# Order of work on four engines: offsets and priorities in the list scheduler of a two-layer recurrent, attention and expert kernel

**Profile.** The page is one execution under the profiler, slowest core; times in us unless marked ns, Lnnn a source line. Parts: engine busy times, 40 slices in busy tenths (PEclk is TensorE's granted clock), DMA queues, the critical chain, the costliest instruction groups (busy, mean ns, idle before and its releaser), DMA issues.

```text
span 909.7 us, 20686 instructions
## 1 busy us (share of the span) xinstructions
PE 711.9 (78%) x7337; PEld 531.2 (58%) x7351; DVE 633.5 (70%) x1521; ACT 506.1 (56%) x901; POOL 393.1 (43%) x470
## 2 busy tenths in 40 slices
PE   3788787689899875898998869876996689698830
PEld 1555564457676643575666547753775467598830
DVE  4686775598879674978786759647675699276645
ACT  2544654375676743665767456654666375587711
POOL 7452632570535053606240544019201537368880
PEclk9899998799999996999999879999999699899975
DMA  7700000000000000000000000000000445222104
GB/s 189 198 1 1 1 1 1 1 1 3 1 2 3 1 1 3 1 2 1 2 2 1 1 1 2 2 1 1 2 1 1 116 150 174 63 71 71 62 39 144
DMA packets 43839, 30.03 MB, mean 33 GB/s; under 512 B 7650, under 2 KB 41692, under 8 KB 43484
## 3 DMA queue, kind: packets, MB, share of 16 engines
q1 hardware_dynamic: 39932, 23.17, 8.8%
q0 software_dynamic: 2560, 5.25, 1.5%
q10 hardware_dynamic: 1248, 0.28, 0.2%
HBM read 18.98 MB, written 9.44 MB: 31 GB/s over the span
## 4 chain that ended last, share of the span: by engine, by line
PE 44%; DVE 19%; POOL 14%; issue 12%; ACT 9%; DMA 1%; DVEq 0%; POOLq 0%; ACTq 0%; SPq 0%
PE psM L793 19%; PE psO L878 5%; ACT arena L1160 5%; PE psT L836 4%; PE psS L863 4%; POOL arena L1844 3%; POOL arena L1847 3%; DVE arena L1490 3%; PE psS L827 3%; POOL yt_scratch L1870 3%; DVE PR L1378 3%; POOL RS L1823 2%; ACT L1160 2%; PE psO L793 2%; DVE arena L1477 2%
## 5 line engine op out<-in xcount | busy, mean ns | idle before, releaser
L793 PE MATMUL psM<-arena 128*128 128x128 f32 (+7 forms) x1168 | 274.9, 379 | 47.9 <-DVE arena L1490 28.9
L793 PEld LDWEIGHTS psM<-arena 128*128 128x128 f32 (+5 forms) x1168 | 159.9, 194 | 103.9 <-DVE arena L1490 43.5
L1160 ACT ACTIVATE arena<-psT 128x512 f32<-128x512 f32 (+3 forms) x296 | 149.4, 530 | 119.8 <-PE psT L836 38.7
L1160 ACT ACTIVATE arena<-psM 128x512 f32<-128x512 f32 (+2 forms) x168 | 88.5, 542 | 126.0 <-PE psM L793 124.9
L1822 POOL TENSOR_SCALAR RS<-MV 128x2 f32<-128x2 f32 x56 | 13.0, 232 | 288.6 <-DVE MV L1526 200.0
L1372 DVE TENSOR_REDUCE MX<-psS 128x4 f32<-128x512 f32 (+1 forms) x160 | 102.7, 683 | 42.5 <-PE psS L863 22.4
L1844 POOL TENSOR_TENSOR arena<-arena,powm 128x8 f32<-128x8 f32 x64 | 111.1, 1736 | 5.3
L1160 ACT ACTIVATE PR<-PR 128x512 f32<-128x512 f32 x160 | 95.0, 627 | 17.7 <-DVE PR L1378 17.4
L1378 DVE TENSOR_TENSOR PR<-psS,MX 128x512 f32<-128x512 f32 x160 | 102.3, 681 | 0.0
L836 PE MATMUL psT<-ident,PR 128*128 128x128 f32 x640 | 92.1, 279 | 12.0 <-ACT PR L1160 8.2
L836 PEld LDWEIGHTS psT<-ident,PR 128*128 128x128 f32 x640 | 71.5, 142 | 36.7 <-issue 23.5
(11 more groups left out here) (198 smaller groups left out, 1162.9 us busy)
## 6 DMA issues: line engine op xcount, KB each, us to landing
arena<-in_L_ffn_w SPq DMA_DIRECT2D x50, 128.0 KB, 2.5
xg_scratch<-zeros SPq DMA_DIRECT2D x12, 256.0 KB, 3.7
arena<-xg_scratch SPq DMA_DIRECT2D x12, 256.0 KB, 2.8
arena<-yt_scratch SPq DMA_DIRECT2D x4, 512.0 KB, 5.4
arena<-in_L_ffn_wqkv SPq DMA_DIRECT2D x2, 768.0 KB, 4.6
arena<-in_L_ffn_ln_g SPq DMA_DIRECT2D x1, 1024.0 KB, 7.0
arena<-in_L_ffn_ln_b SPq DMA_DIRECT2D x1, 1024.0 KB, 10.0
out<-arena SPq DMA_DIRECT2D x4, 256.0 KB, 2.2
```

What stands on the lines that cost most here:

```text
L793: return nc.tensor.matmul(o, lhsT, rhs, start=start, stop=stop)
L1160: return nc.scalar.activation(o, i, f, **kw)
```

**Timings so far.**

- time, median of 3 executions: 916.9 us (916.38 to 917.66)
- time of the profiled execution: 911.62 us
- span of the profiled execution: 909.7 us, granted PE clock 0.929 of full speed
- PE busy: 711.9 us (78%)
- DVE busy: 633.5 us (70%)
- ACT busy: 506.1 us (56%)
- POOL busy: 393.1 us (43%)
- chain that ended last: PE 44%, DVE 19%, POOL 14%, issue 12%, ACT 9%

**Task.**

```python
xn = layernorm(x)
s = recurrence(xn, Wa, ba, Wb, bb, Wc, bc, Wd, bd, Wy, by)   # scan over time, 32 states
g = silu(local_attention_ffn(xn, ...))                      # 2 layers: 8 heads of 64, window 64,
                                                            # rotary with xpos, then LN, gelu-gated FFN (341)
x = x + s * g
xn = layernorm(x)
s = causal_attention(xn, Wq, Wk, Wv, Wo, bo)                # 16 heads of 8, per batch of 256 tokens
g = silu(sparse_experts(xn, ...))                           # top 2 of 16 experts, SwiGLU 128-256-128, LN each
return x + s * g
```

**Patch.** Two tables are added to the scheduler, both keyed by section, piece and engine. KEPT_FOR shifts the start by which a piece is compared with the others: a positive number ranks the piece earlier than it can start, so that its engine is kept free for it, and a negative number ranks it later, so that it lets others go first. The piece's real start in the model is unchanged. URGENT is added to the work behind a piece, which decides between pieces that can start within 0.05 us of each other. Beside that, routing step 13 counts at least 45 us of work behind it, and with it every routing step before. No piece is added, taken away or resized, and the waits that each piece carries are the same in kind.

```diff
--- before.py
+++ after.py
@@ -126,6 +126,49 @@
          "O": ("V", "bP")}
 FREED_BY = {"x": "ACT", "qk": "DVE", "x1T": "ACT"}
 SLACK, NEVER = 0.05, 1e9
+
+PLACED, SENDING = 13, 45.0
+
+
+KEPT_FOR = {
+    "FIRST": {
+        (('E', 0, 0, 2), 'ACT'): -0.3, (('oT', 1, 1), 'ACT'): 2.0, (('qkT', 0, 5), 'ACT'): 1.0,
+        (('O', 1, 0, 0), 'DVE'): 2.0, (('scale', 0, 4), 'DVE'): -2.5, (('hT', 1, 1), 'PE'): -1.0,
+        (('v', 1, 1), 'PE'): 0.2,
+    },
+    "BODY": {
+        (('T', 0, 1, 1), 'ACT'): -2.5, (('bT', 1, 0, 0), 'ACT'): 0.2, (('oT', 1, 2), 'ACT'): -1.0,
+        (('O', 0, 1, 3), 'DVE'): 0.5, (('qk', 1, 3), 'DVE'): -2.5, (('scale', 1, 4), 'DVE'): 1.0,
+        (('w1', 1, 0, 1), 'DVE'): 0.2, (('V', 0, 0, 3), 'PE'): 2.0, (('V', 1, 0, 1), 'PE'): 0.2,
+        (('bO', 0), 'PE'): -1.0, (('hT', 0, 1), 'PE'): 1.0, (('qkT', 0, 4), 'PE'): 0.5,
+        (('qkT', 0, 5), 'PE'): 1.0, (('sh', 0, 0), 'PE'): 1.0, (('v', 0, 0), 'PE'): -0.3,
+    },
+    "TAIL": {
+        (('E', 0, 0, 3), 'ACT'): -0.3, (('E', 1, 1, 0), 'ACT'): 2.0, (('bT', 0, 1, 2), 'ACT'): -2.5,
+        (('bT', 1, 0, 0), 'ACT'): 1.0, (('oT', 1, 0), 'ACT'): 1.0, (('O', 1, 1, 0), 'DVE'): 1.0,
+        (('bN', 0, 1), 'DVE'): -1.0, (('w2', 0, 0), 'DVE'): 2.0, (('T', 1, 1, 0), 'PE'): 0.5,
+        (('bS', 0, 1, 1), 'PE'): -2.5, (('bT', 1, 0, 3), 'PE'): 0.2, (('bT', 1, 2, 2), 'PE'): -2.5,
+        (('bv', 1), 'PE'): 0.5, (('v', 1, 1), 'PE'): 0.2,
+    },
+    "LAST": {
+        (('bE', 1, 0, 2), 'ACT'): -0.3, (('route', 20), 'DVE'): -2.5,
+    },
+}
+URGENT = {
+    "FIRST": {
+        (('T', 1, 1, 1), 'PE'): -5, (('qk', 1, 3), 'PE'): -5,
+    },
+    "BODY": {
+        (('scale', 1, 5), 'DVE'): -40, (('bS', 1, 0, 0), 'PE'): -15, (('bS', 1, 0, 1), 'PE'): 40,
+        (('qk', 1, 6), 'PE'): -40, (('x', 1, 0), 'PE'): 40,
+    },
+    "TAIL": {
+        (('T', 1, 1, 1), 'ACT'): 5, (('oT', 1, 1), 'PE'): 15, (('w1', 0, 0, 0), 'PE'): 40,
+    },
+    "LAST": {
+        (('bE', 0, 1, 0), 'ACT'): -40,
+    },
+}
 PACE = 12.5
 EXPERT_LOAD = 3.6
 B_QUADS, B_UNITS, ROUTE_STEPS = 3, 12, 25
@@ -251,6 +294,9 @@
 
 
     after = section_items(head, rest, attn, final)
+    name = {(True, True, False): "FIRST", (True, True, True): "BODY", (False, True, True): "TAIL",
+            (False, False, True): "LAST"}.get((head, rest, attn))
+    kept, urgent = KEPT_FOR.get(name, {}), URGENT.get(name, {})
     length = {(i, e): duration(i, e) for i in after for e, _ in PARTS[i[0]]}
     before, followers, behind = {}, {p: [] for p in length}, {}
     for i, parts in after.items():
@@ -263,6 +309,8 @@
     def work_behind(p):
         if p not in behind:
             behind[p] = length[p] + HANDOVER + max([work_behind(q) for q in followers[p]], default=0)
+            if p[0] == ("route", PLACED):
+                behind[p] = max(behind[p], length[p] + SENDING)
         return behind[p]
 
     done, order, free_at = {}, {e: [] for e in ENGINE_NAMES}, dict.fromkeys(ENGINE_NAMES, 0.0)
@@ -344,10 +392,10 @@
 
     left = list(length)
     while left:
-        can = [(start(p), p) for p in left if all(q in done for q in before[p])]
-        t0, first = min(can, key=lambda c: c[0])
-        t, p = min((c for c in can if c[1][1] == first[1] and c[0] <= t0 + SLACK),
-                   key=lambda c: -work_behind(c[1]))
+        can = [(t, p, t - kept.get(p, 0)) for p in left if all(q in done for q in before[p]) for t in (start(p),)]
+        _, first, t0 = min(can, key=lambda c: c[2])
+        t, p, _ = min((c for c in can if c[1][1] == first[1] and c[2] <= t0 + SLACK),
+                      key=lambda c: -work_behind(c[1]) - urgent.get(c[1], 0))
         left.remove(p)
         free_at[p[1]] = done[p] = t + length[p]
         order[p[1]].append(p[0])
```

**Effect.** The edit saved 3.4% of the run time.

The changed kernel takes 885.06 us, the kernel before 917.15 us in the runs beside it: a ratio of 0.966, 95% interval 0.9639 to 0.9681. The profiled executions took 885.32 and 911.62 us. That one of before was on the quick side of its timed runs, so the two traces, with spans of 909.7 and 883.1 us, hold 26.6 us of the 32 us.

The account below looks back on a forecast made before the run. The prediction took no engine as full, the bound being PE's waits for pieces following one another across engines. From 916.9 us it took 11 for idle time and 1 for routing: 905 us, 8 times in 10 between 892 and 920.

Parts of the forecast that it names:

- the sign: Whole kernel: faster by over 0.2%, chance 0.70; within 0.2%, 0.11; slower by over 0.2%, 0.19.
- FIRST: Section FIRST: an order better suited to real durations takes about 3 us of PE's idle time.
- The mis-sized term: FIRST, both BODY passes, TAIL: a tenth of PE's 109.3 us idle goes, 3, 3 each and 2, together 11 us.
- Routing: Start of LAST: urgent routing lets GpSimd's 32 sends start sooner, but attention waits for it; 1 us counted.
- its first step: Routing in LAST: GpSimd's sends start some 5 us sooner and end near 778 us.
- The other side: Engines kept free idle, attention in LAST ends later: 2 us lost in each of five, 3 more; 930 us, half 923; slower 0.19.

**Why the prediction was wrong: the sign was right, the size about a third.**

**The main cause.** The change lets PE stand idle less while its work stays the same: over FIRST, the two passes of BODY and TAIL its idle time fell from 117.0 to 93.5 us, and the stages up to the end of TAIL became 25.0 us shorter together, of 26.6 us between the two traces. BODY gave 4.6 and 7.3 us, TAIL 12.5, half of the whole. With the numbers of BODY alone the kernel took 902.2 us instead of 916.5, with both passes as short as in the full change, while TAIL took 172.8 us, no less than before.

**The mis-sized term.** The prediction took a tenth of PE's idle time, 11 us: 3 in FIRST, 3 in each pass of BODY and 2 in TAIL. It was a fifth, 23.6 us, and TAIL was wrong by most, 12.5 us instead of 2. Two things went into that 2. The rows behind it ended at 676 us and so left out TAIL's last 29 us: they showed 21.0 of its 28.7 us of idle time. And every section got about the same share, whatever its idle time waited for. TAIL's was bunched: in 50 of its 171.5 us PE stood idle 15.5 us, while the eight q and k pieces of layer 1 (projections whose norm GpSimd works out) passed GpSimd in 27.3 us and the second batch's causal attention, which needs none of them, was listed behind them. A stretch like that can be seen in the trace before any change: PE at 11.6 of 20 us beside GpSimd at 19.0.

**What the place of that attention is worth.** After the change it is listed ahead of and among the eight pieces. Pushing it back behind them, in the changed kernel, made TAIL 165.6 us instead of 159.0 and undid 6.6 of its 12.5 us. Bringing it forward alone, in the kernel before, gave 3.4. The two agree when TAIL is cut where the eight pieces end. With the attention early, what lies behind the pieces takes 58.4 us in the changed kernel and 58.9 in the kernel before; with it late, 65.5 and 66.8. So its place is worth 7 to 8 us there. But alone it stands in the pieces' way, and they end 109.3 instead of 104.7 us after TAIL's start; the other entries bring their end to 100 to 101 us, wherever the attention lies. TAIL's 12.5 us are 8.4 behind the pieces and 4.1 up to their end.

The 50 us in which PE idled 15.5 us and idles 5.1 after the change are therefore not filled by this attention alone: with it pushed back PE idled 6.5 us in them. Which of TAIL's seventeen entries bring the pieces forward was not separated.

**What stays open in BODY.** No run took BODY's twenty entries apart. Of its 11.9 us, 8.0 are PE's idle time; the rest is PE's busy time, which in the second pass was 3.8 us less at a granted clock of 0.96 instead of 0.93. Which waits the entries closed there is not shown.

**The rival causes.** ScalarE loads its function tables eight times less often (43 instead of 51). That is not the main cause: with tanh in place of gelu, which leaves 12 loads in the kernel before and 10 in the changed one, the two still differ by 28.1 of 32 us, give or take some 4. In TAIL the difference even grew, from 12.5 to 17.9 us, of which 12.1 lie behind the eight pieces. In BODY it shrank from 11.9 to 7.0 us, so there the loads may be worth up to 5 us, by one trace of each kernel. Nor is it GpSimd's cost as such: with its part of a q or k piece made cheaper, by a multiplication in place of a power, the kernel before gained 2.2 us in TAIL, since DVE then filled 19.7 of 20 us of that stretch. The clock has a small part at most: the granted clock had a median of 0.922 in the 30 executions of the kernel before that stood beside the experiments, and 0.930 in 11 of the changed one. Among those 30, a clock higher by 0.01 went with about 3.4 us less, which gives an estimate of 3 of the 32 us; whether the new order brings that clock is not shown.

**Routing.** The prediction had the sends start 5 us sooner, and then let attention take that back, for 1 us. The sum was near by luck (LAST went from 81.2 to 80.7 us), for its first step was false: the first send comes 34.8 us into LAST instead of 34.3. The rule that calls routing urgent changes no engine's list at all. What moved in LAST are the last five routing steps, which now come behind most of the attention.

**FIRST.** Priced at 3 us; its idle time did fall by 3.8 us, but PE was busy 3.2 us longer at a granted clock of 0.91 instead of 0.93, and the stage gained 0.6 us. Lists like the one before took 177.5 to 179.5 us here in four profiles, at granted clocks of 0.93 to 0.90, so a gain of 1 to 2 us can't be told from the clock.

**The other side.** It was said that engines kept free would stand idle. In TAIL's first 50 us PE does idle 5.0 us instead of 1.9, though no run shows that a kept engine is the reason. The next 50 us paid that back three times over.

**What to carry to other kernels.**

Price a new order by where the idle time lies: cut each stage into slices of 10 to 20 us and look for those in which PE waits while one other engine is full, then ask what independent work is listed behind them. Then count both sides: what gets shorter behind the slice when that work moves forward (here 7 to 8 us), and how much later the work in the slice ends (here 4.6 us). Before a priority is priced, see whether it changes any list. Time on the chain of waits is not what taking it away gains, since the next chain may be close behind: loads that held about 20 us of the chain gave 6.6 us when most of them were gone.

**What the runs showed of the hardware.**

A table switch of ScalarE cost 1.3 us, with hardly any time beside it. In the chain of waits of the kernel before, at the start of TAIL:

```profile
537.63 0.66 ACT arena L1160 x2
538.29 0.02 issue
538.30 1.28 ACT L1160
539.59 0.01 issue
539.60 0.67 ACT PR L1160 x2
```

The load (1.28 us) lies between two activations with 0.01 to 0.02 us on either side; 43 of the 51 loads of that trace lie so, with at most 0.03 us. The Trainium skill, "ScalarE: Activation LUTs", section "What ACT_TABLE_LOAD costs", gives 1283 ns for the load, with which the trace agrees, and a drain of about 1380 ns more for each switch, which the trace doesn't show here. Of 39 loads taken away, 50.0 us of ScalarE's time, the kernel before gained 6.6 us.

Interleaving has a price on DVE: its addition of two 128x512 tiles in SBUF went from 767 to 882 ns on average, with a median of 684 ns in both. One of the long ones in the changed kernel:

```profile
239.08 1.27 POOL L1895 TENSOR_TENSOR arena<-arena 128x512 f32<-128x512 f32 x1
239.34 1.56 DVE L1546 TENSOR_TENSOR arena<-arena 128x512 f32<-128x512 f32 x1
```

It began 0.26 us into an addition of GpSimd and ended 0.55 us after it. Eleven of the changed kernel's additions like it began inside one of GpSimd's and ended 0.53 to 0.55 us after it. The Trainium skill, "SBUF — State Buffer", section "SBUF: two separate sides", says that such a DVE operation and a GpSimd operation exclude each other for a whole instruction; these pairs agree. Over 64 additions the difference in the means is 7.4 us of DVE time that the new order adds.
